# Two batches' attention: two pipes of 32 units each, or one pipe of 64

**Profiler page.** The page is one execution under the profiler, slowest core; times in us unless marked ns, Lnnn a source line. Parts: engine busy times, 40 slices in busy tenths (PEclk is TensorE's granted clock), DMA queues, the critical chain, the costliest instruction groups (busy, mean ns, idle before and its releaser), DMA issues.

```text
span 1351.9 us, 18180 instructions
## 1 busy us (share of the span) xinstructions
PE 1315.1 (97%) x6075; PEld 1083.0 (80%) x6075; DVE 870.2 (64%) x1174; ACT 682.5 (50%) x943; POOL 398.8 (30%) x338
## 2 busy tenths in 40 slices
PE   6999999999999999999999898999999999999997
PEld 5888888888888888888886676787888888888886
DVE  5644444444485444444445857877999999999994
ACT  3333333333344333333335757752878877877874
POOL 2222222222255222222223626727322222112211
PEclk9999999999999999999999999998999999999999
DMA  7223222222222222222210000323435841466300
GB/s 257 94 104 106 101 93 93 93 93 93 94 94 94 94 102 106 101 93 93 93 63 0 1 1 0 133 87 133 133 100 189 304 150 27 150 217 216 91 9 1
DMA packets 51065, 138.39 MB, mean 102 GB/s; under 512 B 5440, under 2 KB 5952, under 8 KB 51008
## 3 DMA queue, kind: packets, MB, share of 16 engines
q1 hardware_dynamic: 45776, 127.17, 26.1%
q0 software_dynamic: 5232, 10.50, 3.8%
HBM read 223.63 MB, written 10.22 MB: 173 GB/s over the span
## 4 chain that ended last, share of the span: by engine, by line
PE 91%; DVE 5%; ACT 2%; issue 1%; DMA 0%; POOLq 0%; SPq 0%; ACTq 0%
PE bank L1381 28%; PE bank L1383 28%; PE bank L1382 28%; PE bank L1389 4%; DVE activated L1155 1%; DVE probT_lo L1162 1%; PE bank L1541 1%; PE bank L1613 1%; ACT prob L806 1%; PE bank L1542 1%; DVE q_o L1099 0%; ACT probT_hi L800 0%; DVE gu_lo L1082 0%; DMA x_res<-in_x 0%; PE bank L1643 0%
## 5 line engine op out<-in xcount | busy, mean ns | idle before, releaser
L475 POOL TENSOR_TENSOR ctxN_lo<-ctxN_raw,ctxN_hi 128x512 fp32r<-128x512 f32 x128 | 165.3, 1291 | 505.3 <-DVE ctxN_hi L984 505.3
L990 DVE TENSOR_TENSOR hid<-bank,activated 128x512 f32<-128x512 f32 x128 | 88.4, 691 | 277.8 <-ACT activated L683 277.8
L683 ACT ACTIVATE activated<-bank 128x512 f32<-128x512 f32 x128 | 76.6, 598 | 361.3 <-PE bank L1383 361.3
L1381 PE MATMUL bank<-xT_hi,ctxT_lo 128*128 128x512 f32 x512 | 200.5, 392 | 2.1 <-DVE ctxT_lo L977 2.1
L1382 PE MATMUL bank<-xT_lo,ctxT_hi 128*128 128x512 f32 x512 | 199.8, 390 | 0.0
L1383 PE MATMUL bank<-xT_hi,ctxT_hi 128*128 128x512 f32 x512 | 199.7, 390 | 0.0
L1381 PE MATMUL bank<-ctxN_hi,hidT_lo 128*128 128x512 f32 x512 | 199.4, 389 | 0.1
L1383 PE MATMUL bank<-ctxN_hi,hidT_hi 128*128 128x512 f32 x512 | 199.2, 389 | 0.0
L1382 PE MATMUL bank<-ctxN_lo,hidT_hi 128*128 128x512 f32 x512 | 199.2, 389 | 0.0
L1082 DVE TENSOR_TENSOR gu_lo<-raw,gu_hi 128x2048 fp32r<-128x2048 f32 x69 | 156.4, 2292 | 10.1 <-ACT gu_hi L743 4.9
L1381 PE MATMUL bank<-gu_hi,xT_lo 128*128 128x512 f32 x376 | 149.0, 396 | 1.3 <-issue 0.5
(11 more groups left out here) (237 smaller groups left out, 2408.6 us busy)
## 6 DMA issues: line engine op xcount, KB each, us to landing
raw<-in_gate_up SPq DMA_DIRECT2D x69, 1024.0 KB
ctxT_raw<-in_ctx_turned SPq DMA_DIRECT2D x64, 512.0 KB, 3.7
ctxN_raw<-in_ctx_rows SPq DMA_DIRECT2D x64, 512.0 KB, 4.6
wo_raw<-in_gate_up SPq DMA_DIRECT2D x23, 1024.0 KB
xn<-in_down SPq DMA_DIRECT2D x23, 1024.0 KB
x_res<-in_down SPq DMA_DIRECT2D x23, 1024.0 KB
out_x<-x_res SPq DMA_DIRECT2D x8, 256.0 KB, 2.5
xn_rows<-xn SPq DMA_DIRECT2D x8, 256.0 KB, 2.3
```

What stands on the lines that cost most here:

```text
L475: nc.gpsimd.tensor_tensor(ctxN_lo[:, k % 2, :], ctxN_raw[:, (k // 2) % 2, k % 2, :], f32(ctxN_hi[:, k % 2, :]), ALU.subtract).then_inc(ctx ...
L683: nc.scalar.activation(activated[:, k % 2, :], X1[k % 2][:, :], ACT.Gelu_apprx_tanh).then_inc(gelu_done, 1)
L990: V.tensor_tensor(hid[:, k % 2, :], X1[k % 2][:, :], activated[:, k % 2, :], ALU.mult).then_inc(hid_done, 1)
L1381: nc.tensor.matmul(out_ap, l_lo, r_hi, start=start and i == 0, stop=False)
```

**Old kernel.**

| what | value |
|---|---|
| time, median of 3 runs | 1353.73 us (1352.9 to 1354.41) |
| the profiled execution's own time | 1353.64 us |
| its span in the profile | 1351.9 us |
| TensorE busy in the span | 1315.1 us (97%) |
| VectorE busy | 870.2 us (64%) |
| ScalarE busy | 682.5 us (50%) |
| GpSimd busy | 398.8 us (30%) |
| mean granted TensorE clock | 0.995 |

**Reference program.**

```python
x = x + cross(layernorm(x), ctx)                 # stage a, 2 batches of 512 rows
x = x + attention(layernorm(x))                  # stage b, where the change acts
x = x + mixture_of_8_experts(layernorm(x))       # stage c, top 2 of 8 experts

def attention(xn):                               # DIM 512, 8 heads of 64, one shared k and v
    xn = layer_norm(xn, norm_w, norm_b)
    q = heads(xn @ Wq) * SCALE
    k, v = split(xn @ Wkv)
    attn = softmax(q @ k.T)                      # per batch: 8 heads, 512 x 512
    out = (attn @ v) @ Wo
    return layer_norm(out, out_norm_w, out_norm_b)
```

**Change tried.** The two loops become one over 64 units. k, v and the attention output of batch 0 get storage of their own. Batch 1's k, v and q projections and batch 0's output projection, transposes and norm are put at given steps of the one loop, in bank 7 and in the banks of the head outputs while these are idle. The norm of batch 0's output no longer copies it and takes its mean and variance by statistics: ScalarE's square with a sum gives the variance, and VectorE multiplies by the norm's weights out of PSUM. The exponentials have four buffers instead of five.

```diff
-    SLOTS = 5
+    SLOTS = 4
...
-        K_BANK, V_BANK = (bank[0], bank[7]), (bank[1], bank[6])
-        Q_BANK = ((bank[2], bank[4], bank[5], bank[7]), (bank[7], bank[4], bank[5], bank[7]))
-
-        NORM_BANKS = ((bank[7], bank[7], bank[7], bank[6]), (bank[2], bank[3], bank[4], bank[2]))
-        Y_OF = (bank[2:4] + bank[0:2], (bank[0], bank[1], bank[6], bank[4]))
+        K_BANK, V_BANK = (bank[0], bank[7]), (bank[1], bank[7])
+        Q_BANK = ((bank[2], bank[4], bank[5], bank[7]), (bank[5], bank[7], bank[4], bank[7]))
+
+        B_TURN, Z_TURN = (bank[5], bank[7], bank[7], bank[4]), (bank[7], bank[5], bank[7], bank[7])
+        Y_OF = ((bank[5], bank[7], bank[7], bank[4]), (bank[0], bank[1], bank[6], bank[4]))
...
@@ -315,46 +315,49 @@
 
         TURN_LAG, SPLIT_LAG = 5, 4
         OUT_LAG = SPLIT_LAG + TB + 2
-        PIPE = UNITS + OUT_LAG
-
-        def pair_out(u):
-
-            w = u - OUT_LAG + 1
+        ALL = B * UNITS
+        PIPE = ALL + OUT_LAG
+
+        def pair_out(v):
+
+            w = v - OUT_LAG + 1
             return w // (2 * TB) if w >= 0 and w % (2 * TB) == 2 * TB - 1 else None
 
-
-
-
-
-        ADD_AT, B_STAT_AT, B_SCALE_AT = 0, 4, 10
-
-
-        Y_SHIFT_AT, C_STAT_AT, C_NORM_AT = 3, 14, 33
-        X_BIAS_AT = 20
-        TURN_AT, TURN_EVERY = (22, 36), (3, 1)
-        Q_AT = {1: 2, 2: 7, 3: 18}
-        KV_AT = 35
-        RW_AT = 1
+        def oT(n):
+
+            b, p = n // PAIRS, n % PAIRS
+            return (xT_hi[:, p, 0:S], xT_lo[:, p, 0:S]) if b == 0 else (q_o[:, p, 0, :], q_o[:, p, 1, :])
+
+        ADD_AT, B_STAT_AT, B_SCALE_AT = 0, 1, 6
+        Q_AT = ({1: 2, 2: 5, 3: 7}, {0: 28, 1: 34, 2: 36, 3: 39})
+        B_TURN_AT, KV_AT, V_TURN_AT, X_BIAS_AT, RW_AT = (13, 14, 18, 20), 24, 29, 24, 35
+        Y_AT, Z_TURN_AT, C_NORM_AT = (45, 47, 52, 53), (57, 61, 62, 66), 66
         LOGIT_AT = PIPE - 2
...
+            for v in range(ALL):
+                pool.wait_ge(inv_done, v + 1)
+                p = prob[:, v % SLOTS, :]
+                nc.gpsimd.tensor_tensor(p, p, row_inv[:, v:v + 1].broadcast_to([P, S]), ALU.mult).then_inc(prob_done, 1)
+                if v == B_STAT_AT + TB:
+                    power("b", 1)
+                t = tile_at(v, B_SCALE_AT + 2, 1)
+                if t is not None:
+                    b_bias(t)
+                t = tile_at(v, X_BIAS_AT, 2)
+                if t is not None:
+                    x_bias(TB + t)
+                t = tile_of(v - 3, Y_AT)
+                if t is not None:
+                    power("y", t)
+                t = tile_of(v - 6, Y_AT)
+                if t is not None:
+                    y_add(t)
+            power("c", 0)
+
             def rows_of(index, dst, table):
                 return nc.gpsimd.indirect_dma_start(out=dst, out_offset=None, in_=table,
...
+            for v in range(PIPE):
+                if 0 <= v - SPLIT_LAG < ALL:
+                    w = v - SPLIT_LAG
+                    i, h = w % TB, w // TB
+                    act.wait_ge(prob_turned, w + 1)
+                    if h >= 2:
+                        act.wait_ge(pv_done, h - 1)
+                    nc.scalar.activation(probT_hi[:, h % 2, :, tile_cols(i)], quarters(TURN[w % 2]),
+                                         ACT.Copy).then_inc(probT_hi_done, 1)
+                if v < ALL:
+                    act.wait_ge(max_done, v + 1)
+                    if v >= SLOTS:
+                        act.wait_ge(prob_turned, v - SLOTS + 1)
+                    nc.scalar.activation(prob[:, v % SLOTS, :], SIM[v % 3][:, :], ACT.Exp,
+                                         bias=neg_max[:, v:v + 1], accum_out=row_sum[:, v:v + 1]).then_inc(exp_done, 1)
+                t = tile_at(v, B_SCALE_AT + 1, 1)
+                if t is not None:
+                    act.wait_ge(norm_rstd["b"], 2)
+                    act.wait_ge(b_scaled, TB + t + 1)
+                    nc.scalar.activation(xn[:, t, :], xn[:, t, :], ACT.Copy,
+                                         scale=rstd["b"][:, TB + t:TB + t + 1]).then_inc(b_weighted, 1)
+                for r in range(2):
+                    for b, p in q_at(v - r):
+                        q_hi(b, p, (r,))
+                t = tile_of(v, B_TURN_AT)
+                if t is not None:
+                    xT_hi_tile("b", TB + t, B_TURN)
+                t = tile_of(v, Z_TURN_AT)
+                if t is not None:
+                    xT_hi_tile("c", t, Z_TURN)
+                n = pair_out(v)
+                if n is not None:
+                    act.wait_ge(pv_done, 2 * n + 2)
+                    nc.scalar.activation(oT(n)[0], HEAD_OUT[n % 2][:, :], ACT.Copy).then_inc(oT_hi_done, 1)
+                if v == KV_AT + 1:
+                    k_hi(1)
+                if v == V_TURN_AT:
+                    v_hi(1)
+                if v == RW_AT:
+                    act.wait_ge(rw_centred, 1)
+                    nc.scalar.activation(rw[:, :, 0, :], rw_raw[:], ACT.Copy).then_inc(rw_hi_done, 1)
+                t = tile_of(v - 1, Y_AT)
+                if t is not None:
+                    y_square(t)
+                t = tile_of(v - 5, Y_AT)
+                if t is not None:
+                    y_scale(t)
 
 
...
+            def c_behind(v):
+
+                t = tile_of(v - 2, Y_AT)
+                if t is not None:
+                    y_eps(t)
+                    V.tensor_tensor(y_sb[:, t, :], Y_OF[0][t][:, :], ow_row[:], ALU.mult).then_inc(y_scaled, 1)
+                t = tile_of(v - 9, Y_AT)
                 if t is not None:
                     dve.wait_ge(self_added, t + 1)
                     stat_tile("c", x_res[:, t, :], t)
-                if u == C_STAT_AT + 3 * TB - 2:
...
+            for v in range(PIPE):
+                if v < ALL:
+                    dve.wait_ge(sim_done, v + 1)
+                    V.tensor_reduce(neg_max[:, v:v + 1], SIM[v % 3][:, :], AX_X, ALU.max, negate=True).then_inc(max_done, 1)
+                if 0 <= v - 1 < ALL:
+                    dve.wait_ge(exp_done, v)
+                    V.reciprocal(row_inv[:, v - 1:v], row_sum[:, v - 1:v]).then_inc(inv_done, 1)
+                if 0 <= v - SPLIT_LAG < ALL:
+                    w = v - SPLIT_LAG
+                    i, h = w % TB, w // TB
+                    dve.wait_ge(probT_hi_done, w + 1)
+                    V.tensor_tensor(probT_lo[:, h % 2, :, tile_cols(i)], quarters(TURN[w % 2]),
+                                    f32(probT_hi[:, h % 2, :, tile_cols(i)]), ALU.subtract).then_inc(probT_lo_done, 1)
+                b_behind(v)
+                c_behind(v)
+                for r in range(2):
+                    for b, p in q_at(v - 1 - r):
+                        q_lo(b, p, (r,))
+                t = tile_of(v - 1, B_TURN_AT)
+                if t is not None:
+                    xT_lo_tile("b", TB + t, B_TURN)
+                t = tile_of(v - 1, Z_TURN_AT)
+                if t is not None:
+                    xT_lo_tile("c", t, Z_TURN)
+                n = pair_out(v - 1)
+                if n is not None:
+                    dve.wait_ge(oT_hi_done, n + 1)
+                    V.tensor_tensor(oT(n)[1], HEAD_OUT[n % 2][:, :], f32(oT(n)[0]), ALU.subtract).then_inc(oT_lo_done, 1)
+                if v == KV_AT + 2:
+                    k_lo(1)
+                if v == V_TURN_AT + 1:
                     v_lo(1)
+                if v == RW_AT + 1:
+                    dve.wait_ge(rw_hi_done, 1)
+                    V.tensor_tensor(rw[:, :, 1, :], rw_raw[:], f32(rw[:, :, 0, :]), ALU.subtract).then_inc(rw_lo_done, 1)
 
 
...
+            def y_tile(t):
+
+                if t == 0:
+                    pe.wait_ge(oT_lo_done, PAIRS)
+                elif t == 1:
+                    pe.wait_ge(proj_lo_done, B * LOS)
+                elif t == 2:
+                    pe.wait_ge(y_scaled, 2)
+                else:
+                    pe.wait_ge(oT_lo_done, PAIRS + 1)
+                product(Y_OF[0][t][:, :], [((xT_hi[:, p, tile_cols(t)], xT_lo[:, p, tile_cols(t)]), (wo_hi[:, p, :], wo_lo[:, p, :]))
+                                           for p in range(PAIRS)]).then_inc(y_done, 1)
 
...
+            for v in range(PIPE):
+                if v < ALL:
+                    b, h, i = v // UNITS, v % UNITS // TB, v % TB
+                    if v % (2 * TB) == 0:
+                        pe.wait_ge(proj_lo_done, LOS * b + split_to(h // 2))
+                    if v == 2:
+                        pe.wait_ge(cross_added, TB + 1)
+                        pe.wait_ge(v_lo_done, 1)
+                    if v >= 3:
+                        pe.wait_ge(exp_done, v - 2)
+                    q = q_o[:, h // 2, h % 2, tile_cols(i)]
+                    nc.tensor.matmul(SIM[v % 3][:, :], q, kT_lo[b], start=True, stop=False)
+                    nc.tensor.matmul(SIM[v % 3][:, :], q, kT_hi[b], start=False, stop=True).then_inc(sim_done, 1)
+                if v >= OUT_LAG:
```

(212 more changed lines are left out.)

116 lines of the change are left out of this document (14 added, 102 removed).

**Outcome.** New time over old: 0.997, so close to no change.

| | before | after |
|---|---|---|
| time, median of 11 runs each | 1353.68 us | 1348.98 us |
| lowest to highest | 1349.79 to 1354.42 | 1345.86 to 1350.89 |
| profiled execution, its span | 1353.64, 1351.9 us | 1349.13, 1347.4 us |
| last maximum of the attention, in the profile | 878.05 us | 876.04 us |
| first logits read for the routing, in the profile | 909.63 us | 906.70 us |

The ratio is 0.997 with a 95% interval of 0.9959 to 0.9981: faster by 0.3%, about 4 us, where 11 us were forecast. Over the whole kernel the engines' work is nearly the same: TensorE is busy for 1312.3 us (1315.1 before), VectorE for 869.1 us (870.2).

A forecast was written before the change was run, and what follows sets the result against it. No single engine was taken as full; VectorE's 124.7 us of work at 81% needs about 154 of the attention's 165 us, so 11 us go and the experts start earlier by as much: 1342.5 us, range 1335.5 to 1350.

The forecast's parts named there:

- the sum: Over the attention's 165 us: VectorE's 124.7 us of work at the loops' 81% needs about 154 us, so 11 us go.
- Ten steps of filling and draining go: Between the two loops: ten steps of filling and draining the pipe go as the gap is removed; no separate size given.
- a projection stalls the units behind it: In the merged loop: a projection of 12 passes, 2.6 us, stalls the units behind it, so part may not come.
- the first steps are near full on VectorE: At the merged loop's start: the first 30 steps carry earlier norms and projections on a VectorE already near full.
- four buffers instead of five cost nothing: At the exponentials: four buffers should cost nothing, since ScalarE already waits for the transpose that frees the slot.
- The stalls of 1 us at each of sixteen pieces: In the merged loop: added in-order waits stall the pipe 1 us per inserted piece, giving about 1359 us; slower, chance 0.08.

**Why the prediction was right on the direction and wrong on the size.**

Forecast were 1342.5 us, 11 us less; measured were 1348.98 us, 4.7 us less by the medians and 4 us by the ratio (2.6 to 5.5). The range of 1335.5 to 1350 held it.

The main cause: the 21 us between batch 0's loop and batch 1's were not free time. TensorE was busy for 20.4 of them, and merging the loops moves that work in between the units, where nearly all of it is on the path just the same. From the maximum of unit 31 to that of unit 32 the kernel gained 24.6 us, and it lost 5.8 us in the seven units ahead, 2.7 us of them a wait that is new, and 18.1 us in the 31 behind. With 32 of the output projection's 48 passes left out, the kernel before became 7.3 us faster and the kernel after 6.8 us: they were hidden in neither.

- **The step that failed** is the sum. It took VectorE's 124.7 us of work, divided it by the 81% that VectorE reached in the loops, and got 154 us for the attention, 11 us less. It left out TensorE's work, of which it set the 88 to 91% aside as partly overlap. VectorE sets the pace only near the start of the merged loop (it is busy for 26.00 of the first 28 us, up to unit 11); behind it TensorE does. With 12.7 us of VectorE's work taken out of the last 32 units, the kernel gained 2.9 us, and TensorE was still busy for 73.75 of 76 us. From 752 us on VectorE was busy for 73% of the time, not 81%. The profile before already had what the sum should have used: TensorE was busy for 149.1 of the 165 us, and 154 us would have asked it for 97%.
- **"Ten steps of filling and draining go"** was counted as a gain. Those steps did go, but the drain held TensorE's passes for ten units and transposes for five, and these took the same 0.23 and 0.44 us in their new places. TensorE's idle time in this gap was 0.6 us of 21. What more was won lay between the units: in units 32 to 63 its waits fell from 5.7 to 2.7 us.
- **That a projection stalls the units behind it** was named as a loss and is seen once, at 2.73 us, before the first unit of batch 1, with 1.4 us of low clock behind it (which the kernel before has at another unit). With batch 1's first q projection issued one step earlier the stall was gone and the kernel was 1.6 us faster. That is a quarter of the 6.5 us between forecast and result, and within the intervals of the two times; by the trace too the stall is not their main cause.
- **That the first steps are near full on VectorE** was right: VectorE was busy for 26.00 of the merged loop's first 28 us. With the maxima of the first 32 units taken over a quarter of the columns, 12.8 us less work, the trace is 2.9 us ahead by unit 20 and no further at unit 63, and the kernel took 2.0 us less.
- **That four buffers instead of five cost nothing** agrees with the trace: the exponentials wait 17.5 us for maxima, and none of their waits is listed for a transpose that frees a buffer. In the program ScalarE's split ahead of each exponential waits for the same transpose.
- **The stalls of 1 us at each of sixteen pieces**, the way to a slower kernel, did not come. TensorE's waits from 724 to 900 us add up to 15.1 us, where they were 15.8.

Where the 4 us that did come were saved is shown in part. From unit 0's maximum to the routing's first logits it takes 185.93 us before and 181.99 us after, 3.9 us less. 2.3 us of that come in units 0 to 24, of which about 1.4 us are a stretch of low clock that the trace before has at unit 3; the trace after has one as long at unit 32, so the two cancel. 0.7 us are the balance of the gap and its return, and 0.9 us lie between the last unit and the logits. Where the work of the gap met waits, it was hidden: in units 32 to 63 TensorE waited 2.7 us instead of 5.7 us. Which piece of the change each belongs to was not tried apart.

On the price of a pass, the Trainium skill ("TensorE: Matmul & The Clock Gate", section "Back-to-back issue gap") gives an isolated pass of 512 columns as 512 / 2.4 + 2.5 = 216 ns and a sustained stream as about 131 ns. Here a sustained stream takes 0.23 us a pass. That is near the first figure, and the measurement decides: the work that left the gap, 24.7 us, is priced by the trace alone.

**What to carry to other kernels.**

Before merging two pipes, read the gap between them for the engine that sets the pace around it: what that engine does in the gap has to be paid for again between the units, except where it falls into waits of the same engine there. Here the gap held 0.6 us of such idle time, and the waits in the 31 units behind it shrank by 3.0 us. Add up the work of each engine over the whole stretch, not of one: by VectorE's 124.7 of 165 us 11 us less looked easy, by TensorE's 149.1 us they asked for 97% busy. To see whether work is hidden, leave some of it out on both sides of the change.

**What the runs showed that was not expected.**

A wait of the same length, at the same place, had a stretch of low clock behind it in one trace and none in another. In the kernel after, TensorE waits 2.73 us before unit 32, the first of batch 1, and the granted clock is 0.50 from 795.36 to 797.78 us. With 32 passes of the output projection left out only behind this point, it waits the same 2.73 us, the granted clock is 1.00 from 795 to 797 us, and unit 32's passes start 0.23 us apart. From the timeline of TensorE in that kernel:

```profile
794.37 0.50 PE L1515 MATMUL bank<-kT_lo,q_o 128*128 128x512 f32 x1 [2.73 <-DVE q_o L1079]
794.71 0.39 PE L1516 MATMUL bank<-kT_hi,q_o 128*128 128x512 f32 x1
794.94 0.40 PE L1358 MATMUL bank<-probT_hi,vp_lo 128*128 128x512 f32 x1
...
795.99 0.48 PE L1515 MATMUL bank<-kT_lo,q_o 128*128 128x512 f32 x1
```

From one unit's first pass to the next it takes 1.62 us here (794.37 to 795.99) and 3.01 us in the kernel after (794.77 to 797.78). So one stretch of low clock is worth 1.4 us, about a third of what the whole change gave. It fell at unit 3 in the kernel before and at unit 32 in the kernel after. Single traces of two kernels can't be compared more closely than that.
